# Two attention stages of a fused model: value products of two steps in one visit, both rope forms in one product, two orders changed

### Which function is being tuned?

```python
# layer 1: rope on q and k of every head, then plain softmax attention
att = jnp.einsum('bqhd,bkhd->bhqk', q, k) / jnp.sqrt(HD)
y = jnp.einsum('bhqk,bkhd->bqhd', softmax(att), v)
# layer 3: latent keys and values, one rope part shared by all heads, causal
c_kv = x @ W_kv_down
k_rope = rotary(c_kv @ W_k_rope)          # [b, t, 32]
q_rope = rotary(x @ W_q_rope)             # [b, t, 32]
k, v, q = c_kv @ W_k_up, c_kv @ W_v_up, x @ W_q
scores = (q . k per head + (q_rope . k_rope)[:, None]) / sqrt(16 + 32)
attn = softmax(causal(scores)) @ v
# rotary(x) = x * cos + swapped_halves(x) * sin
```

### Which lines change?

In the first attention (`attention`) two calls change their place: on TensorE `outputs(b - 1, 1)` stands ahead of `turn_maxima` in step 1, and on VectorE `normalize(b - 1)` moves from the end of step 4 to the end of step 5, behind `subtract_maxima`.

In the last attention (`causal_attention`) the plain and the swapped rope form become one product with 64 output rows in place of two with 32; the sine table is loaded to partitions 32 to 63 to meet the second form there. The value products of steps i and i + 1 are made together at odd steps, five steps after the first of them; the ring of transposed probabilities grows from three to four.

```diff
+                        if i == 1 and exists(b - 1):
+                            outputs(b - 1, 1)
                         if i in TURNS and exists(b + 1 - TURNS[i]):
                             turn_maxima(b + 1 - TURNS[i], TURNS[i])
                         if i == 7 and exists(b):
                             outputs(b, 0)
-                        if i == 1 and exists(b - 1):
-                            outputs(b - 1, 1)
...
-                        if i == 4 and exists(b - 1):
+                        if i == 5 and exists(b - 1):
                             normalize(b - 1)
...
-            self.sin = self.buffer("sin", [DR, N], a["sin3"])
+            self.sin = self.buffer("sin", [2 * DR, N], (lambda b: b[DR:2 * DR, :], a["sin3"]))
...
-        pT = r.sb("pT", [Q0, 3, 3, 2, 84])
+        pT = r.sb("pT", [Q0, 4, 3, 2, 84])
...
-                        for e in range(2):
-                            last = nc.tensor.matmul(bank[0:DR, e * N:(e + 1) * N], wkr[:, 0, e, :], ckv[:, :], start=True, stop=True)
+                        last = nc.tensor.matmul(bank[0:2 * DR, 0:N], wkr[:, 0, :, :].rearrange("p e d -> p (e d)"), ckv[:, :], start=True, stop=True)
                     elif what == "qr":
-                        for e in range(2):
-                            for k in range(KD):
-                                last = nc.tensor.matmul(bank[0:DR, e * N:(e + 1) * N], wqr[:, k, e, :], xs[s][:, k, :],
-                                                        start=(k == 0), stop=(k == KD - 1))
+                        for k in range(KD):
+                            last = nc.tensor.matmul(bank[0:2 * DR, 0:N], wqr[:, k, :, :].rearrange("p e d -> p (e d)"), xs[s][:, k, :],
+                                                    start=(k == 0), stop=(k == KD - 1))
...
                     if g == 0:
                         pe.wait_ge(o_ready, 2 * b + q + 2)
                     if q == 0:
-                        pe.wait_ge(early_read, NG * b + i + 1)
+                        pe.wait_ge(early_read, NG * b + i + 2)
                     else:
-                        pe.wait_ge(t_read, NG * b + i - NG + 3)
-                    for kt in KTS[q]:
+                        pe.wait_ge(t_read, NG * b + i - NG + 4)
+                    both = [(kt, u) for kt in KTS[q] for u in (i, i + 1)] if g % 3 == 0 or g == 4 else [(kt, u) for u in (i, i + 1) for kt in KTS[q]]
+                    for kt, u in both:
                         w = QT[kt][1]
+                        k, h0, n = GROUPS[STEPS[u][1]]
                         for h in range(n):
                             x, j = (h0 + h) // PAIRS, (h0 + h) % PAIRS
                             last = nc.tensor.matmul(po[32 * j:32 * j + 32, k * N + t0:k * N + t0 + m],
-                                                    v[s][0:w, kt, k * PAIRS + j, x, :], pT[0:w, i % 3, h, kt, 0:m],
+                                                    v[s][0:w, kt, k * PAIRS + j, x, :], pT[0:w, u % 4, h, kt, 0:m],
                                                     start=(x == 0 and kt == 0), stop=(x == 1 and kt == KTS[q][-1]))
-                    if g == NG - 1:
+                    if g == NG - 2:
                         last.then_inc(o_done, 1)
...
-                        late(p, before, s, i, outputs, 4)
+                        if i % 2:
+                            late(p, before, s, i, outputs, 5)
...
-                    nc.vector.tensor_tensor(rr[:, 1, :], bank[0:rows_, N:2 * N], sin[:, :], ALU.mult).then_inc(pj_read, 1)
+                    nc.vector.tensor_tensor(rr[:, 1, :], bank[rows_:2 * rows_, 0:N], sin[rows_:2 * rows_, :], ALU.mult).then_inc(pj_read, 1)
```

More of the change, by code:

```diff
@@ L1662, in outputs @@
                     t0, m = QT[q]
-                    k, h0, n = GROUPS[g]
                     if g == 0:
@@ L1705, in _ @@
                 each_period(pe, period)
-                outputs(B - 1, 1, NS - 4)
                 for i in (NS - 2, NS - 1):
                     turn(B - 1, 1, i)
-                    outputs(B - 1, 1, i - 1)
-                outputs(B - 1, 1, NS - 1)
+                    outputs(B - 1, 1, NS - 4 if i == NS - 2 else NS - 2)
                 spread_inverses(B, B - 1, "o1")
@@ L1750, in turned @@
                     src = pt[i % 2][0:Q0, 0:n * 168].rearrange("p (h k m) -> p h k m", h=n, k=2)
-                    nc.scalar.activation(pT[0:Q0, i % 3, 0:n, 0, 0:Q0], src[:, :, 0, 0:Q0], ACT.Copy).then_inc(early_read, 1)
+                    nc.scalar.activation(pT[0:Q0, i % 4, 0:n, 0, 0:Q0], src[:, :, 0, 0:Q0], ACT.Copy).then_inc(early_read, 1)
                 def sequence(b):
@@ L1862, in turned @@
                         src = pt[i % 2][0:w, 0:n * 168].rearrange("p (h k m) -> p h k m", h=n, k=2)
-                        last = nc.vector.tensor_copy(pT[0:w, i % 3, 0:n, kt, 0:m], src[:, :, kt, 0:m])
+                        last = nc.vector.tensor_copy(pT[0:w, i % 4, 0:n, kt, 0:m], src[:, :, kt, 0:m])
                     last.then_inc(t_read, 1)
```

### What does the profiler show before the change?

How to read it: one execution, slowest core, us unless ns; L and a number is a source line. 1 busy time by engine, 2 the same in 40 slices (tenths; PEclk the granted TensorE clock), 3 DMA queues, 4 the chain that set the end, 5 groups by cost and what they waited for, 6 DMA issues and landing times. The chain is left out here.

```text
span 2841.2 us, 55853 instructions
## 1 busy us (share of the span) xinstructions
PE 2513.1 (88%) x17720; PEld 2000.0 (70%) x17721; DVE 1368.7 (48%) x3646; ACT 979.8 (34%) x3075; POOL 591.3 (21%) x578
## 2 busy tenths in 40 slices
PE   5899999789999499998799889699994999999597
PEld 3466767689999366666788557699993666666596
DVE  6566664511111477663566631311114888887411
ACT  2311211124334133331222334143342766665132
POOL 2000001223333132320000320133331222222132
PEclk9899999789999699996899869699997999999598
DMA  5000000443222200000100030333222000001552
GB/s 143 5 0 0 0 0 14 161 133 82 35 37 32 60 2 2 2 2 1 45 0 0 4 97 27 116 96 98 37 34 62 2 0 0 0 0 38 173 156 59
DMA packets 86042, 124.48 MB, mean 44 GB/s; under 512 B 15384, under 2 KB 70807, under 8 KB 85887
## 3 DMA queue, kind: packets, MB, share of 16 engines
q1 hardware_dynamic: 62654, 93.60, 10.8%
q0 software_dynamic: 22640, 29.17, 6.4%
q10 hardware_dynamic: 640, 0.30, 0.1%
HBM read 94.23 MB, written 33.60 MB: 45 GB/s over the span
## 5 line engine op out<-in xcount | busy, mean ns | idle before, releaser
L2428 ACT ACTIVATE ffn_hid<-ffn_ph,ffn_b 128x128 f32<-128x128 f32 x872 | 320.2, 367 | 493.1 <-PE ffn_ph L2408 433.4
L2408 PEld LDWEIGHTS ffn_ph<-ffn_xbT,moe_w 128*128 128x128 f32 x3488 | 411.9, 194 | 11.0 <-issue 5.5
L2408 PE MATMUL ffn_ph<-ffn_xbT,moe_w 128*128 128x128 f32 x3488 | 412.9, 277 | 4.3 <-DVE ffn_xbT L2441 2.7
L2415 PE MATMUL ffn_py<-moe_w,ffn_hid 128*128 128x256 f32 x1744 | 394.5, 379 | 0.0
L2415 PEld LDWEIGHTS ffn_py<-moe_w,ffn_hid 128*128 128x128 f32 x1744 | 322.9, 190 | 39.3
L2377 POOL DMA_INDIRECT hd_dram<-ffn_yb,ffn_put x109 | 173.2, 1589 | 338.5 <-DVE ffn_yb L2453 338.5
L2368 POOL DMA_INDIRECT ffn_xb<-xnd_dram,ffn_take x115 | 119.5, 1039 | 425.6 <-DVE ffn_take L2458 223.9
L1765 ACT ACTIVATE attn_pr<-attn_sc,attn_nb 82x165 f32<-82x165 f32 (+1 forms) x512 | 198.7, 389 | 21.1 <-PE attn_pt L1656 15.8
L2449 DVE TENSOR_TENSOR ffn_ya<-ffn_py,moe_b 128x256 f32<-128x256 f32 x109 | 46.3, 424 | 329.2 <-PE ffn_py L2415 329.2
L2441 DVE COPY ffn_xbT<-ffn_pt 128x256 f32<-128x256 f32 x112 | 47.5, 424 | 320.2 <-PE ffn_pt L2399 318.2
L1348 ACT ACTIVATE attn_pT<-attn_pt 82x660 f32<-82x660 f32 (+1 forms) x128 | 91.7, 717 | 188.5 <-PE attn_pt L1234 188.5
(11 more groups left out here) (315 smaller groups left out, 4329.2 us busy)
## 6 DMA issues: line engine op xcount, KB each, us to landing
moe_w<-in_W_dram SPq DMA_DIRECT2D x48, 1024.0 KB, 7.8
hd_dram<-h SPq DMA_DIRECT2D x6, 720.0 KB, 4.8
xnd_dram<-layer_xn SPq DMA_DIRECT2D x6, 720.0 KB, 6.7
hd_dram<-h SPq DMA_DIRECT2D x6, 600.0 KB, 4.2
xnd_dram<-layer_xn SPq DMA_DIRECT2D x6, 600.0 KB, 4.1
moe_b<-in_b_dram SPq DMA_DIRECT2D x24, 128.0 KB, 8.8
h<-hd_dram SPq DMA_DIRECT2D x4, 720.0 KB, 7.2
out_dram<-hd_dram SPq DMA_DIRECT2D x1, 2640.0 KB, 10.7
```

Of the source, the lines that this page charges most:

```text
L2408: last = nc.tensor.matmul(ph[m % 4][:, 0:SB], w1[s][:, k, m * P:(m + 1) * P], xbT[:, k, :], start=(k == 0), stop=(k == KD - 1))
L2415: last = nc.tensor.matmul(py[:, 0:D], hid[:, m, :], w2[s][:, m, :], start=(m == 0), stop=(m == KF - 1))
L2428: nc.scalar.activation(hid[:, m, :], ph[m % 4][:, 0:SB], func, bias=b1[:, ds((WS * i + s) * KF + m, 1)]).then_inc(h_ready, 1)
```

### What were the times without the change?

| what | value |
|---|---|
| median of three runs | 2841.33 us (2840.21 to 2851.71) |
| profiled execution, its own time | 2842.97 us |
| its span in the trace | 2841.2 us |
| TensorE matmul busy | 2513.1 us, 88% of the span |
| VectorE busy | 1368.7 us, 48% |
| ScalarE busy | 979.8 us, 34% |
| GpSimd busy | 591.3 us, 21% |
| mean granted TensorE clock | 0.924 of full speed |

### What did the forecast say?

TensorE's own in-order work was taken to set the pace in both attention stages. 2841 us less 16 us in the first and 25 us in the last gave 2800 us, 8 times in 10 between 2782 and 2819 us.

### Did it help?

New time over old: 0.9927, so faster.

| | before | after |
|---|---|---|
| median of six runs | 2841.61 us (2840.21 to 2853.50) | 2824.02 us (2814.03 to 2832.98) |
| ratio after / before | | 0.9927, 95% interval 0.9903 to 0.9951 |
| profiled execution | 2842.97 us, span 2841.2 us | 2814.03 us, span 2812.2 us |
| TensorE matmul busy | 2513.1 us | 2478.3 us |
| VectorE busy | 1368.7 us | 1369.1 us |

The kernel is 0.7% faster, about 21 us by the ratio (14 to 28 us), where 41 us were forecast. The profiled execution is the quickest of the six, and some 4 us of its 29 us were gained ahead of the first attention, in work that the change doesn't touch. So the two stages are the better measure: 10 and 13 us in this trace. The stage times run from the start of the first instruction named to the start of the last.

The account below looks back on a forecast made before the run.

Parts of the forecast that it names:

- The step that failed: Both attention stages: TensorE's in-order work sets the pace, so 1.6 of 2.0 us saved per last-attention period count.
- First attention: First attention: two TensorE waits, 1.2 us a period, go; 18 us over 15 periods, of which 16 us counted.
- Both old waits: First attention: TensorE's waits of 0.8 us before a value projection and 0.4 us before the second maxima turn vanish.
- The later maximum: First attention: VectorE's last maximum of a period comes later, so 16 us are counted of 18 us.
- Rope products: Last attention: rope products fall to half their passes; 1.31 us and 0.75 us lose about 1.0 us a period.
- Grouped visits: Last attention: merging two column-tile visits saves 0.10 to 0.19 us, six times a period, 0.6 us or more.
- TensorE's wait of 0.4 us until VectorE had read the value products of the half before: Last attention: this 0.4 us wait falls away, as the second half's first products come a step later.
- The wait for the next input: Last attention, end of period: TensorE's 1.0 us wait is partly lengthened by what the second half saves.
- The count: Last attention: of 2.0 us saved a period 1.6 us count, times 16, giving 25 us.
- The way to the other side: Both attentions: VectorE and ScalarE pushed into TensorE's path, new waits of 1.5 us a period, 2850 us; slower: 0.02.

### Why was the prediction wrong in size and right in direction?

It forecast 2800 us (2782 to 2819), 41 us off; the measured median is 2824.02 us, outside the range, and the ratio gives 21 us, which a second chip repeats (0.9925). The main cause of the gain is that TensorE has about 2.4 us less to do in a period of the last attention, and loses two waits of 1.2 us together in a period of the first. The main cause of the shortfall is that in both stages the other engines were close behind TensorE, and new waits took up about half of what was saved. The last attention shows it best: TensorE's busy time in a period fell from 23.75 to 21.38 us, but the period only from 25.26 to 24.02 us. With 0.8 us of useless products put into TensorE's wait for its next input the period was 23.95 us: it was not TensorE's work that held it there.

- The step that failed is the one from TensorE's work to the period: that TensorE's in-order work sets the pace, so that of 2.0 us saved in a period of the last attention 1.6 us would count. It fitted the kernel before, where TensorE ran back to back but for 1.4 us of a period. After the change it no longer does: work and an old wait of together 2.8 us went, and new or longer waits of 1.6 us came. VectorE's list took 20.9 us of a 25.2 us period before and 20.8 of 24.0 us after. VectorE also waits about 2 us a period for TensorE's scores and transposes, so neither engine alone fills the period. What holds it at 24.0 us stays open, as no run shortened VectorE's or ScalarE's list.
- First attention, 16 us forecast: 10 us in three of the six traces with the changed orders (325.1 or 325.2 us in place of 335.0), and 3 us in the other three (331.7 us), where the clock fell earlier at the stage's end. Timed with these two orders alone, the kernel gave a ratio of 0.9951. Both old waits, 0.8 us for VectorE's subtraction of the maxima and 0.4 us before the second turn of the maxima, vanished as said. But TensorE now waits 0.3 us for normalize before the value products, and 0.2 us for VectorE's maximum before the scores. The later maximum was foreseen and priced at 2 us in sum, the wait for normalize at nothing; the two are worth about 0.55 us a period, some 8 us over 15 periods. The period went from 19.61 to 18.93 us.
- Rope products, 1.0 us a period forecast: their rows lost 0.8 us, and 0.37 us of it came through to the period. That is shown by the changed kernel with the two rope forms put back into products of their own (24.39 against 24.02 us). The rest became a wait: TensorE comes to the product that spreads the inverses of the sums before GpSimd has widened them, 0.8 us with the forms together and 0.4 us with them apart. No wait at this place was foreseen.
- Grouped visits (the value products of two steps made together in TensorE's four column tiles), 0.10 to 0.19 us each forecast: 0.20 to 0.22 us by the rows, so this term was sized too small. The rows show a cost that a visit pays once: 0.34 us with one pass (the products with one of the two tiles of keys), 0.49 us with two, 0.76 us with the four of two steps together. The page "TensorEngine Tiling (Array Packing)" of the Trainium skill, section Key Properties, says that changing the tiling mode drains TensorE. That the visit has a cost per entry agrees with the trace of the changed kernel, which doesn't show the drain itself.
- TensorE's wait of 0.4 us until VectorE had read the value products of the half before: gone, as said. The wait for the next input: longer, as said, by 0.6 us.
- The count, 1.6 us a period times 16 (25 us): an undisturbed period gives 1.24 us, and the loop has thirteen such from head to head. What lies before and behind these thirteen gained nothing in sum (between 1 us longer and 1 us shorter in three traces of the changed kernel). The stage lost 13 to 15 us in these traces.
- Not in the prediction: the clock. Before, all thirteen periods had the full granted clock, with 1.0 us as TensorE's longest wait. After, one or two of the thirteen in each trace had it at half (1.2 instead of 2.4 GHz) for part of their time, behind a wait of up to 1.7 us, and took 1.5 to 2.1 us longer: 2 to 4 us in sum. In the one trace with that wait filled none did, but with the rope forms apart four did, so what makes it fall is not shown.
- The way to the other side that the prediction named, VectorE and ScalarE pushed into TensorE's path and new waits of 1.5 us a period, came true in the last attention as a mechanism: 1.6 us of new waits. They ate more than half of the saving and not more than all of it.

Together, in the trace of the 2814.03 us execution: 10 and 13 us. Of the 18 us or so that this falls short of the 41, some 6 are the first attention's new waits, 5 the smaller gain of a period in the last attention, 6 the head and tail of its loop, which were counted as three more periods and gave nothing, and 2 the clock in one of the thirteen. Where the clock fell earlier in the first attention, 3 us and 13 to 15 us are left; the timed ratio gives 21 us (14 to 28).

### What carries over to other kernels?

Work taken from the engine that sets the pace is worth only the distance to the next engine's chain, stage by stage: before counting a saving, ask when each of its later waits would end without it. VectorE was busy for 83% of a period of the last attention before the change, with its waits unevenly spread: such an engine can be that next chain at one place of the period and wait itself at another. So 0.8 us of TensorE's work cost nothing in its wait for the next input, and 0.37 us ahead of another wait. Visits to the column tiles are worth grouping here, as each pair saved 0.20 to 0.22 us. And periods at the head and tail of a pipeline should be counted apart: here they gave nothing.

### What did the runs show of the hardware?

In the last attention of the changed kernel the granted clock fell to half in single periods, though TensorE was busy for more than 21 of 24 us in an undisturbed one and never waited longer than 1.7 us in one piece. The timeline after such a wait, with the clock at half from the second row on: the same rope product that takes 0.78 us at full clock takes 1.36 us, and a visit of 20 takes 1.30 us in place of 0.76 us.

```profile
2232.22 0.82 PE L1589 MATMUL attn_pj<-attn_xs,attn3r_wkvd 128*128 128x165 f32 x4 [1.73 <-DVE attn_xs L1794]
...
2233.83 1.36 PE L1595 MATMUL attn_pj<-attn_xs,attn3r_wqr 128*64 128x165 f32 x4
...
2235.89 1.30 PE L1674 MATMUL attn_po<-attn_pT,attn_v 83*32 83x82 f32 x20
```

Most periods with the same wait kept the full clock, so the wait alone doesn't decide it; what does was not tried. The page "TensorE: Matmul & The Clock Gate" of the Trainium skill, Part 1, says that the clock is set by how busy TensorE has been recently. The traces agree in part: each fall stands behind the wait for the next input, there were none before the change, and none in the thirteen periods of the one trace with 1.0 us of that wait filled. But with the rope forms apart TensorE was idle for less of a period (2.2 against 2.7 us), and four of the thirteen periods had a fall in place of one or two.

The same kernel also loses time to the clock at the end of the first attention, where its pipeline drains. The windows of that end (from, to, length, then busy us and instructions of PE, PEld, DVE, ACT, POOL, then the granted clock, the DMA share and GB/s), in the trace of the 2814.03 us execution and in that of the 2828.19 us execution of the changed kernel:

```profile
1275.00:1335.00 60.00, 51.13 (x421) 37.45 (x422) 20.24 (x70) 11.03 (x22) 6.49 (x12) 0.69 0.01 1
```

```profile
1275.00:1337.00 62.00, 52.07 (x436) 35.63 (x428) 20.46 (x59) 11.63 (x19) 2.16 (x4) 0.58 0.01 1
```

In the second the clock was down earlier and the stage took 331.7 us in place of 325.1 us. That is half of the distance between the two executions, and larger than the 2 to 4 us that the falls cost in the last attention. Of the six traces with the changed orders of the first attention, three have 325 us and three 331.7 us. The kernel before took 335.0 us in its only trace, with the clock full until the last 40 us of the stage, so whether its own end varies in the same way is not shown.
